# Perceiver block on one core: where the weights' low parts are made, what is loaded first, and how the rows are stored

## Chip, cores and metric

One core of one Trainium2 chip runs the whole program in one launch. The metric is the device time of that launch in microseconds (us). A run shows the launch's time; a profiled execution shows in addition its span, from the first to the last recorded instruction.

## What is computed

The reference is a block of three layers on `x` of 128 batches x 32 rows x 256 columns, all float32:

```python
x = x + xattn(layernorm(x), ctx)      # 257 keys for each batch
x = x + retention(layernorm(x))       # a scan over the 32 rows
x = x + ffn(layernorm(x))             # 8 experts, 3 of them for each batch
# ffn: the router picks 3 of 8 experts for each batch b from the mean of its 32 rows
#      out[b] = sum over the 3 picks e of w[b,e] * (gelu(x[b] @ Wa[e]) @ Wb[e])
#      Wa: 8 x 256 x 1024   Wb: 8 x 1024 x 256   tanh-approximated gelu
```

## The kernel before

**Stages.** `attention` computes the first layer and most of the second. `middle` (L652 on) finishes the second, makes the normalised rows turned into columns (`xnT`, 256 features on 2 x 128 partitions, 4096 columns plus a pad), and plans the router. `experts` (L981 on) runs the feed-forward layer. `finish` (L1314 on) turns the sum back into rows, adds the rows of the second layer and stores them. Between `middle` and `experts` there is no barrier: each engine runs through its own instruction list, held only by semaphores.

**The tiles of `experts`.** The jobs (batch, expert) are sorted by expert into 36 tiles. `ORDER` (L34) gives them: `S` tiles of 4 jobs (128 columns), `B` tiles of 16 jobs (512 columns), `M` tiles of 8 jobs (256 columns), as `S`, six times `BBS`, seven `B`, nine `M`, `S`. B and M tiles are "wide". Each tile has its expert's 2 MB of weights loaded by itself, in four parts of 512 KB: part 0 and 1 are the halves of `Wa`, 2 and 3 those of `Wb`. `PARTS` (0, 2, 1, 3) is the order in which they are handled.

**High and low parts.** S tiles multiply in float32. Wide tiles split every operand in a rounded high part and the rest, the low part, and sum three products (`TERMS`). ScalarE makes the high part of a weight part (`high_w`, L1127), and a subtraction on 128x1024 elements makes the low part (`lo_part`, L1045): on GpSimd for parts 0, 2, 1 and on VectorE for part 3 of every wide tile. All of this is done one wide tile ahead, in two sets of buffers. The raw landing buffers exist once, so the load of a part for the next tile waits on SyncE until the low part of the present one is made.

**One wide tile.** It has 8 chunks of 128 hidden features. TensorE runs `up(t, fc)` (L1256, 6 matmuls) and `down(t, fc-2)` (L1283, 6 matmuls) by turns; the last two `down` of the tile before come after `up` of chunk 0 and 1. ScalarE runs the gelu of a chunk twice (L1154 to the high part, L1155 in place), VectorE subtracts (`h_lo`, L1219), and `down` waits for that. Behind chunk 2 to 5 VectorE adds the tile before into `acc`, one job at a time (`combine`, L1183), at addresses that it has read into registers ahead of chunk 0 (`registers`, L1056: one load of the plan and some steps for each job, on VectorE's own instruction sequencer, marked DVEq). ScalarE makes `x_hi` of the next tile behind chunk 2 and the four `high_w` behind chunks 3 to 6. VectorE makes `x_lo` (L1198) behind chunk 4 and its one `lo_part` behind chunk 7. GpSimd, after its three `lo_part`, gathers the columns of the tile after next (`gather`, L1064).

**The beginning.** `middle` on VectorE ends with the router's plan and, behind it, the jobs' weights (L961 to L971), spread over 128 partitions as `wide`. SyncE waits for the plan of the first two tiles, then loads tile 0 in four parts, tile 1 in four parts, and then copies `xnT` to `acc` (`seed`, L732, 4 MB from SBUF to SBUF in two transfers), on which the first `combine` waits. TensorE multiplies the jobs' weights out (`slot_weights`, L804) in tile 1, after the last `down` of tile 0, and ScalarE copies them (L840). ScalarE's list begins with `x_hi` of tile 1, ahead of the gelu of tile 0.

**The end.** Rows lie in memory as batch x 32 + row. `finish` handles 128 consecutive rows at a time (4 batches x 32 rows, one row to a partition): TensorE turns 128 columns of `acc` (L83, `acc` is the loaded operand), VectorE adds the rows of the second layer (L1346), which were stored by `middle` and read back (L1093), and SyncE stores 512 KB at a time (L1351).

Of the kernel before, what the change touches and what calls it, by code (L numbers as in the profile page):

```python
# [13 lines left out]
P = 128  # L14
# [611 lines left out]
def middle(nc, new, m, psum, x3_out):  # L626
# [53 lines left out]
    job_ready, mean_copied, h_done, hid_ready, lg_done, nmx_ready, ex_ready, picked_ready, pos_done, \  # L680
        first_ready, first_done, hot_ready, wide_ready, w_done, col_done, v = (
            sem("o_" + n) for n in ("job_ready", "mean_copied", "h_done", "hid_ready", "lg_done", "nmx_ready", "ex_ready",
                                    "picked_ready", "pos_done", "first_ready", "first_done", "hot_ready", "wide_ready",
                                    "w_done", "col_done", "steps"))
    m.plan_ready, m.w_copied, m.xn_copied, m.w_done = sem("plan_ready"), sem("w_copied"), xn_copied, w_done
# [5 lines left out]
    x3_out_c = x3_out.rearrange("p (j i) d -> p j i d", i=NCH)  # L691
    xnT_c = xnT[:, :, PAD:].rearrange("p c (j i n) -> p c j i n", j=C, i=NCH)
    ON_DVE = (0, NCH // 2, NCH - 1)
# [27 lines left out]
    def on_sp(sp):  # L721
        for i in range(NCH):
            wait_x3(sp, i)
            sp.dma_start(x3_out_c[:, :, i, :], x_c[:, :, i, :]).then_inc(m.x3_stored, 16)
        sp.wait_ge(m.x3_stored, 16 * NCH)
        sp.wait_ge(xn_copied, 2 * NCH)

    def seed(sp):

        sp.wait_ge(pads_made, 2)  # L730
        for dc in range(DC):
            sp.dma_start(m.acc[:, dc, PAD:], xnT[:, dc, PAD:]).then_inc(m.acc_seeded, 16)  # L732

# [108 lines left out]
    def on_dve(dve):  # L842
# [123 lines left out]
        done(dve.reduce_sum(weight_k[:, :], pick_weight[:, :, :], AX.X))  # L966
        dve.wait_ge(col_done, 1)
        to_plan(m.plan, psCol, NSLOT)
        for k in range(TOP):
# [4 lines left out]

    return Stage(on_pool, on_sp, on_pe, on_act, on_dve, seed=seed, slot_weights=slot_weights, copy_weights=copy_weights)

# [4 lines left out]
def experts(nc, new, m, psum, wa, wb, x3_out, route):  # L981
# [85 lines left out]
    def on_sp(sp):  # L1067
        def load(t):
            plan, at = plan_of(sp, t)
            e = sp.value_load(plan[1:2, ds(at, 1)], min_val=0, max_val=E - 1)  # L1070
            w, s = wide_of(t), own_of(t)
            for k in PARTS:
                if is_wide(t):
                    wait_for(sp, w_lo[k], w)
                    dst, landed = part_of(k, raw_a, raw_b), w_in[k]
                else:
                    if s > 0:
                        before = [u for u in range(t) if not is_wide(u)][-1]
                        sp.wait_ge(down_done, downs(before))
                    dst, landed = part_of(k, own_a, own_b), own_in[k]  # L1080
                src = wa[ds(e, 1), :, k * FF // 2:(k + 1) * FF // 2] if k < 2 else \
                    wb[ds(e, 1), (k - 2) * FF // 2:(k - 1) * FF // 2, :]
                sp.dma_start(dst, src.rearrange("e (c p) f -> p (e c) f", p=P)).then_inc(landed, 16)

        for t in range(TILES):
            load(t)
            if t == 1:
                route.parts["seed"](sp)

        last = WIDE[-1]  # L1090
        sp.wait_ge(down_done, downs(WIDE[-2]))
        for i in range(4):
            sp.dma_start(m.x3_back_rows[:, i * NG // 4 * D:(i + 1) * NG // 4 * D].rearrange("p (g d) -> p g d", d=D),  # L1093
                         x3_out[:, i * NG // 4:(i + 1) * NG // 4, :]).then_inc(m.x3_back[i], 16)

    def on_pool(pool):
        POOL = mybir.EngineType.Pool

        def gather_own(t):
            if own_of(t) > 0:  # L1100
# [12 lines left out]
        for k in (2, 3):  # L1113
            lo_part(pool, 0, k)
        gather_wide(1, SIZE["B"])
        for w, t in enumerate(WIDE):
            if w + 1 < len(WIDE):
                set_free(pool, w + 1)
                for k in PARTS[0:3]:
                    lo_part(pool, w + 1, k)  # L1120
            if t + 1 < TILES and not is_wide(t + 1):
                gather_own(t + 1)
            if w + 2 < len(WIDE):
                gather_wide(w + 2, size(WIDE[w + 2]))

    def on_act(act):
# [29 lines left out]

        high_x(0)
        for fc in range(FC):
            gelu_own(0, fc)
            if fc >= 4:  # L1160
                high_w(0, PARTS[fc - 4])
        route.parts["copy_weights"](act)
        for t in range(1, TILES):
            if not is_wide(t):
                for fc in range(FC):
                    gelu_own(t, fc)
                continue
            w = wide_of(t) + 1
            for fc in range(FC):
                gelu_wide(t, fc)  # L1170
                if w < len(WIDE) and fc == 2:
                    high_x(w)
                if w < len(WIDE) and 3 <= fc < 7:
                    high_w(w, PARTS[fc - 3])

    def on_dve(dve):
# [12 lines left out]
        def begin_combine(t):  # L1189
            if t == 0:  # L1190
                dve.wait_ge(m.acc_seeded, 16 * DC)
                dve.wait_ge(m.w_copied, 1)
            dve.wait_ge(down_done, downs(t))
# [8 lines left out]
        dve.wait_ge(m.xn_copied, m.xn_copies)  # L1202
        gather(dve, DVE, WIDE[0], cols, half, half).then_inc(cols_rest, 1)
        low_x(0)
        for k in (0, 1):
            lo_part(dve, 0, k)
        for t in range(1, TILES + 1):
# [20 lines left out]

    def on_pe(pe):
# [64 lines left out]
        for t in range(TILES):  # L1294
            other = t > 0 and is_wide(t) != is_wide(t - 1)
            for fc in range(FC):
# [3 lines left out]
                if t > 0 and fc == 1 and other:  # L1300
                    down(t - 1, FC - 2)
                    down(t - 1, FC - 1)
                    if t == 1:
                        route.parts["slot_weights"](pe)
                if fc >= 2:
# [7 lines left out]
def finish(nc, new, m, psum, out_v):  # L1313
# [34 lines left out]
    def on_sp(sp):  # L1348
        for i in range(STEPS):
            sp.wait_ge(summed, 2 * i + 2)  # L1350
            sp.dma_start(out_v[:, i * G:(i + 1) * G, :], x3_of(i).rearrange("p (g d) -> p g d", d=D)) \  # L1351
                .then_inc(m.x3_stored, 16)
# [31 lines left out]
def program(nc, x, context, x_wq, x_wkv, a_wq, a_wk, a_wv, w1, b1, w2, b2, wa, wb, out):  # L1384
    m = Shared()
    with ExitStack() as whole:
# [20 lines left out]
        with ExitStack() as own:  # L1407
            work = experts(nc, Room(nc, own, whole), m, psum, wa, wb, out_rows, route)
            end = finish(nc, Room(nc, own, whole), m, psum, out_rows)
            stages = (route, work, end)  # L1410
# [52 lines left out]
```

## Time and profile before

| | us |
|---|---|
| runs of the kernel before (three) | 945.32, 942.77, 944.88; median 944.88 |
| the profiled execution, its own time | 943.0 |
| its span | 941.1 |
| TensorE busy | 872.7 (93% of the span) |
| VectorE busy | 531.3 (56%) |
| ScalarE busy | 537.6 (57%) |
| GpSimd busy | 398.6 (42%) |

In the page the stages stand one behind the other: `attention` to about 281 us, `middle` to about 327, `experts` to 923, `finish` to 941. TensorE is busy nearly throughout `experts`; the 7% of the span in which it is not lie mostly in `middle`, at both ends of `experts` and in `finish`.

### The profile page before, as it was taken

Reading aid. Unit: us, or ns where it says so; the run is one execution under the profiler, and the core shown is the slowest. Engines: PE = TensorE matmul, PEld = TensorE weight load, DVE = VectorE, ACT = ScalarE, POOL = GpSimd, SP = SyncE. Lnnn points to the kernel's source line nnn. Section 1 sums busy time; section 2 is a strip of 40 time slices with the busy share of each in tenths; the row PEclk is TensorE's granted clock in tenths of the full one; section 3 lists DMA queues with packets and bytes.
Section 4 is the critical chain, followed back from the end, with each engine's and each line's share of the span. In section 5 each row is a group of like instructions: output and inputs, shape, how many; then the busy total and the mean of one; then the engine's idle time right before and its main releaser. Section 6 shows DMA issues by size and latency. Waiting matters only on the chain.

```text
span 941.1 us, 20456 instructions
## 1 busy us (share of the span) xinstructions
PE 872.7 (93%) x5882; PEld 732.2 (78%) x5882; DVE 531.3 (56%) x1367; ACT 537.6 (57%) x1063; POOL 398.6 (42%) x710
## 2 busy tenths in 40 slices
PE   6799999999973589999999999999999999999995
PEld 4577778777842378888888888888888888899995
DVE  2466666666649734536354545444466655677755
ACT  4365656666624646465656556464666666677750
POOL 3122222222217345454543535252555554578840
PEclk9999999999985779999999999999999999999999
DMA  8844454444203196252534243432223333355595
GB/s 286 266 153 151 151 152 153 149 158 162 83 1 134 57 394 221 91 179 91 171 99 146 102 135 112 136 107 74 89 90 107 100 109 102 124 179 162 160 296 192
DMA packets 97977, 137.01 MB, mean 146 GB/s; under 512 B 4066, under 2 KB 62562, under 8 KB 97634
## 3 DMA queue, kind: packets, MB, share of 16 engines
q1 hardware_dynamic: 97890, 136.00, 44.5%
q8 instruction: 36, 0.59, 0.3%
q14 instruction: 51, 0.42, 0.1%
HBM read 123.41 MB, written 8.39 MB: 140 GB/s over the span
## 4 chain that ended last, share of the span: by engine, by line
PE 63%; DVE 4%; issue 2%; ACT 0%; DVEq 0%; ACTq 0%
PE pair L1283 28%; PE pair L1256 27%; PE pair L1290 3%; PE pair L1265 3%; DVE x_rows L1346 1%; DVE bn L861 1%; DVE ret_q L852 1%; PE pair L83 1%; PE pair L749 0%; DVE pool_w L873 0%; DVEq L1056 0%; PE pair L741 0%; ACT ret_q L812 0%; DVE bn L865 0%; DVE x_all L856 0%
## 5 line engine op out<-in xcount | busy, mean ns | idle before, releaser
L1219 DVE TENSOR_TENSOR h_lo<-pair,h_hi 128x512 fp32r<-128x512 f32 (+1 forms) x224 | 132.2, 601 | 230.3 <-ACT pair L1155 226.4
L1045 POOL TENSOR_TENSOR wa_lo<-raw_a,wa_hi 128x1024 fp32r<-128x1024 f32 x54 | 136.9, 2535 | 211.1 <-ACT wa_hi L1127 211.1
L1154 ACT ACTIVATE h_hi<-pair 128x512 fp32r<-128x512 f32 (+1 forms) x224 | 118.6, 529 | 165.4 <-PE pair L1256 164.5
L1283 PE MATMUL pair<-h_hi,wb_hi 128*128 128x512 f32 (+1 forms) x448 | 160.4, 358 | 8.7 <-issue 8.7
L1256 PE MATMUL pair<-x_hi,wa_hi 128*128 128x512 f32 (+1 forms) x448 | 160.2, 357 | 0.0
L1256 PE MATMUL pair<-x_lo,wa_hi 128*128 128x512 f32 (+1 forms) x448 | 159.1, 355 | 0.0
L1283 PE MATMUL pair<-h_lo,wb_hi 128*128 128x512 f32 (+1 forms) x448 | 159.1, 355 | 0.0
L1256 PE MATMUL pair<-x_hi,wa_lo 128*128 128x512 f32 (+1 forms) x448 | 159.0, 355 | 0.0
L1283 PE MATMUL pair<-h_hi,wb_lo 128*128 128x512 f32 (+1 forms) x448 | 159.0, 355 | 0.0
L1155 ACT ACTIVATE pair<-pair 128x512 f32<-128x512 f32 (+1 forms) x224 | 118.0, 527 | 0.0
L1183 DVE SCALAR_TENSOR_TENSOR acc<-pair,slot_w,acc 128x64 f32 x408 | 90.6, 275 | 33.9 <-PE pair L1290 27.2
L1064 POOL COPY cols<-xnT 128x64 f32 x368 | 82.1, 276 | 48.5 <-issue 48.5
L1283 PEld LDWEIGHTS pair<-h_hi,wb_hi 128*128 128x128 f32 x448 | 84.7, 189 | 22.5 <-issue 10.6
L1256 PEld LDWEIGHTS pair<-x_hi,wa_lo 128*128 128x128 f32 x448 | 84.7, 189 | 12.0
L1283 PEld LDWEIGHTS pair<-h_hi,wb_lo 128*128 128x128 f32 x448 | 84.6, 189 | 11.9
L1256 PEld LDWEIGHTS pair<-x_lo,wa_hi 128*128 128x128 f32 x448 | 84.7, 189 | 11.5
L1256 PEld LDWEIGHTS pair<-x_hi,wa_hi 128*128 128x128 f32 x448 | 84.7, 189 | 11.5
L1283 PEld LDWEIGHTS pair<-h_lo,wb_hi 128*128 128x128 f32 x448 | 84.7, 189 | 11.4
L1045 POOL TENSOR_TENSOR wb_lo<-raw_b,wb_hi 128x1024 fp32r<-128x1024 f32 x29 | 80.5, 2779 | 14.1 <-ACT wb_hi L1127 14.1
L237 POOL TENSOR_SCALAR var_eps_b<-bn2b 128x1 f32<-128x1 f32 x32 | 7.1, 223 | 172.2 <-issue 87.6
L83 PE MATMUL pair<-ident,acc 128*128 128x128 f32 x576 | 74.2, 274 | 3.7 <-DVE acc L1183 1.7
L411 ACT ACTIVATE xnT<-pair 128x512 f32<-128x512 f32 x96 | 53.9, 597 | 29.2 <-PE pair L83 29.2
(203 smaller groups left out, 1388.6 us busy)
## 6 DMA issues: line engine op xcount, KB each, us to landing
acc<-in_ctx_dram SPq DMA_DIRECT2D x32, 1024.0 KB
raw_a<-in_L_ffn_Wa_dram SPq DMA_DIRECT2D x56, 512.0 KB, 3.6
raw_b<-in_L_ffn_Wb_dram SPq DMA_DIRECT2D x56, 512.0 KB, 3.9
own_a<-in_L_ffn_Wa_dram SPq DMA_DIRECT2D x16, 512.0 KB, 5.7
own_b<-in_L_ffn_Wb_dram SPq DMA_DIRECT2D x16, 512.0 KB, 6.6
x_all<-in_x_dram SPq DMA_DIRECT2D x8, 512.0 KB, 7.0
xnT<-in_ctx_dram SPq DMA_DIRECT2D x32, 128.0 KB
out_dram<-x_all SPq DMA_DIRECT2D x8, 512.0 KB, 3.0
```

Source lines behind the costliest of these rows:

```text
L83: return pe.transpose(out, rows, identity)
L411: copy = lambda o, i: act.activation(o, i, ACT.Copy)
L1045: eng.tensor_tensor(part_of(k, wa_s[q][1], wb_s[q][1]), part_of(k, raw_a, raw_b), part_of(k, wa_s[q][0], wb_s[q][0]).bitcast(F32), ALU.sub ...
L1064: last = eng.tensor_copy(dst[:, :, (first + j) * T:(first + j + 1) * T], m.xnT[:, :, ds(v[j], T)])
L1154: act.activation(h_s[fc % 4][0][:, 0:n], hidden, ACT.Gelu_apprx_tanh).then_inc(gelu_done, 1)
L1155: act.activation(hidden, hidden, ACT.Gelu_apprx_tanh).then_inc(gelu_done, 1)
L1183: last = dve.scalar_tensor_tensor(out=m.acc[:, :, ds(v[j], T)], in0=psZ_both[t % 2][:, :, j * T:(j + 1) * T], scalar=m.slot_w[:, slot_of(t ...
L1219: dve.tensor_tensor(lo, psH[fc % 4][:, 0:size(t) * T], hi.bitcast(F32), ALU.subtract).then_inc(h_lo, 1)
L1256: last = pe.matmul(out, wa_s[q][a][:, dc, fc * P:(fc + 1) * P], x_s[q][b][:, dc, 0:n], start=(k == 0), stop=(k == DC * len(TERMS) - 1))
L1265: last = pe.matmul(out, own_a[:, dc, fc * P:(fc + 1) * P], cols_s[:, dc, :], start=(dc == 0), stop=(dc == DC - 1))
L1283: last = pe.matmul(psZ[r][dc][:, 0:n], wb_s[q][a][:, fc, dc * P:(dc + 1) * P], h_s[fc % 4][b][:, 0:n], start=(fc == 0 and k == 0), stop=(f ...
L1290: last = pe.matmul(psZ[r][dc][:, 0:n], own_b[:, fc, dc * P:(dc + 1) * P], own_h[fc % 4][:, :], start=(fc == 0), stop=(fc == FC - 1))
```

## The change

- **Low parts.** GpSimd makes none any more. VectorE makes all four of a wide tile behind chunks 2, 4, 6 and 7, `x_lo` moves from chunk 4 to 3, and ScalarE's `high_w` moves from chunks 3, 4, 5, 6 to 1, 3, 4, 5.
- **Loads.** The parts of tiles 0 and 1 are loaded interleaved: 0.0, 0.1, 0.2, 1.0, 0.3, 1.2, 1.1, 1.3 (tile.part). Both experts' numbers are read before the first load.
- **Seed.** It moves into SyncE's part of `middle`, ahead of all loads of weights, in four transfers: the first six of eight chunks of `xnT` as soon as they are there, the rest after.
- **Jobs' weights.** VectorE computes them behind its first gather, no longer ahead of it. TensorE multiplies them out in tile 0, behind the `up` of chunk 7. ScalarE begins with the gelu of tile 0, makes `x_hi` behind its chunk 2, two `high_w` behind chunks 5 and 7, and two after the copy of the jobs' weights.
- **End.** `finish` takes, for each of the 32 row numbers, that row of all 128 batches: a batch stands on a partition, columns of `acc` are read 32 apart, and a store of 512 KB writes 4 consecutive rows (4 KB) of a batch from a partition. The rows of the second layer are read back in the same way, 8 consecutive rows for each partition.

```diff
-        sp.wait_ge(xn_copied, 2 * NCH)
-    def seed(sp):
-        sp.wait_ge(pads_made, 2)
-        for dc in range(DC):
-            sp.dma_start(m.acc[:, dc, PAD:], xnT[:, dc, PAD:]).then_inc(m.acc_seeded, 16)
+        sp.wait_ge(pads_made, 2)
+        for i0, i1 in ((0, NCH - 2), (NCH - 2, NCH)):
+            sp.wait_ge(xn_copied, 2 * i1)
+            for dc in range(DC):
+                sp.dma_start(acc_c[:, dc, :, i0:i1, :], xnT_c[:, dc, :, i0:i1, :]).then_inc(m.acc_seeded, 16)
+        sp.wait_ge(m.x3_stored, 16 * NCH)
...
+    HIGH_AT, LOW_AT, LOW_X_AT = (1, 3, 4, 5), (2, 4, 6, 7), 3
...
+        own, first = expert_of(0), expert_of(1)
+        for t, e, k in ((0, own, 0), (0, own, 1), (0, own, 2), (1, first, 0), (0, own, 3), (1, first, 2), (1, first, 1),
+                        (1, first, 3)):
+            load(t, e, k)
...
-            sp.dma_start(m.x3_back_rows[:, i * NG // 4 * D:(i + 1) * NG // 4 * D].rearrange("p (g d) -> p g d", d=D),
-                         x3_out[:, i * NG // 4:(i + 1) * NG // 4, :]).then_inc(m.x3_back[i], 16)
+            sp.dma_start(m.x3_back_rows[:, i * T // 4 * D:(i + 1) * T // 4 * D].rearrange("p (t d) -> p t d", d=D),
+                         x3_out[:, i * T // 4:(i + 1) * T // 4, :]).then_inc(m.x3_back[i], 16)
...
-        for k in (2, 3):
-            lo_part(pool, 0, k)
         gather_wide(1, SIZE["B"])
         for w, t in enumerate(WIDE):
-            if w + 1 < len(WIDE):
-                set_free(pool, w + 1)
-                for k in PARTS[0:3]:
-                    lo_part(pool, w + 1, k)
...
-        high_x(0)
         for fc in range(FC):
             gelu_own(0, fc)
-            if fc >= 4:
-                high_w(0, PARTS[fc - 4])
+            if fc == 2:
+                high_x(0)
+            if fc in (5, 7):
+                high_w(0, PARTS[fc // 2 - 2])
         route.parts["copy_weights"](act)
+        for k in PARTS[2:]:
+            high_w(0, k)
...
-                if w < len(WIDE) and 3 <= fc < 7:
-                    high_w(w, PARTS[fc - 3])
+                if w < len(WIDE) and fc in HIGH_AT:
+                    high_w(w, PARTS[HIGH_AT.index(fc)])
...
+        route.parts["slot_values"](dve)
         low_x(0)
-        for k in (0, 1):
+        for k in PARTS:
             lo_part(dve, 0, k)
...
-                if fc == 4 and w < len(WIDE):
+                if fc == LOW_X_AT and w < len(WIDE):
                     low_x(w)
-                if fc == 7 and w < len(WIDE):
-                    lo_part(dve, w, PARTS[3])
+                if fc in LOW_AT and w < len(WIDE):
+                    lo_part(dve, w, PARTS[LOW_AT.index(fc)])
...
-                    if t == 1:
-                        route.parts["slot_weights"](pe)
+                if t == 0 and fc == FC - 1:
+                    route.parts["slot_weights"](pe)
...
+    by_batch = m.acc[:, :, PAD:].rearrange("p c (b t) -> p c b t", t=T)
...
-                        o, c = g * D + dc * P, PAD + (i * G + 2 * h + g) * P
-                        last = turn(pe, psum[2 * (i % BUF) + h][:, o:o + P], m.acc[:, dc, c:c + P], m.ident[:, :])
+                        o, t = g * D + dc * P, i * G + 2 * h + g
+                        last = turn(pe, psum[2 * (i % BUF) + h][:, o:o + P], by_batch[:, dc, :, t], m.ident[:, :])
```

## Rows read from the trace of the kernel before

**Rows 1.** Windows: busy us of each engine (instructions), granted clock, DMA share, GB/s.
```profile
470.00:795.00 325.00, 325.00 (x1565) 273.80 (x1564) 168.42 (x372) 193.90 (x319) 152.52 (x261) 1.00 0.34 107
817.30:905.30 88.00, 82.18 (x672) 80.99 (x672) 66.05 (x127) 65.33 (x147) 69.98 (x78) 1.00 0.58 181
```

**Rows 2.** The chain of waits in the M tiles: start us, us, what.
```profile
804.53 0.99 issue
...
854.28 0.72 PE pair L1256 x6
854.99 0.85 issue
855.85 0.95 PE pair L1283 x6
...
905.32 0.83 issue
```

**Rows 3.** Timeline of VectorE, same M tile: start us, us, instructions [idle before].
```profile
852.05 3.36 DVE L1045 TENSOR_TENSOR wb_lo<-raw_b,wb_hi 128x1024 fp32r<-128x1024 f32 x1
855.33 1.07 DVE L1219 TENSOR_TENSOR h_lo<-pair,h_hi 128x256 fp32r<-128x256 f32 x3
856.33 0.46 DVE L1183 SCALAR_TENSOR_TENSOR acc<-pair,slot_w,acc 128x64 f32 x2
```

**Rows 4.** Timeline of GpSimd and of ScalarE, same M tile.
```profile
851.90 2.43 POOL L1045 TENSOR_TENSOR wa_lo<-raw_a,wa_hi 128x1024 fp32r<-128x1024 f32 x1
...
853.88 0.38 ACT L1155 ACTIVATE pair<-pair 128x256 f32<-128x256 f32 x1
```

**Rows 5.** Line L1056 on VectorE's sequencer, 848:858 and 796:806: ns, first and last start.
```profile
L1056 DVEq FUSED_REGOPS  x8: 183/183/190, 852.4 to 854.3; - x8
...
L1056 DVEq TENSOR_LOAD <-plan x1: 599/599/599, 851.7 to 851.7; - x1
...
L1056 DVEq FUSED_REGOPS  x16: 183/183/190, 800.6 to 804.7; - x16
```

**Rows 6.** Timeline of VectorE and GpSimd in a B tile.
```profile
669.42 1.22 DVE L1045 TENSOR_TENSOR wb_lo<-raw_b,wb_hi 128x1024 fp32r<-128x1024 f32 x1
...
669.28 3.95 POOL L1064 COPY cols<-xnT 128x64 f32 x16 [1.98 <-issue]
```

**Rows 7.** Timeline at the start of the experts: TensorE, SyncE's queue, ScalarE.
```profile
330.96 2.90 PE L1265 MATMUL pair<-cols_s,own_a 128*128 128x128 f32 x12 [3.89 <-DMA own_a<-in_L_ffn_Wa_dram]
...
326.94 0.40 SPq L1083 DMA_DIRECT2D own_a<-in_L_ffn_Wa_dram  x1
...
320.95 2.04 ACT L818 ACTIVATE xnT<-pair 128x512 f32<-128x512 f32 x4
...
334.09 1.06 ACT L1127 ACTIVATE x_hi<-cols 128x1024 fp32r<-128x1024 f32 x1 [9.59 <-DVE cols L1064]
```

**Rows 8.** Windows at the start of the experts; columns as in Rows 1.
```profile
328.30:339.60 11.30, 7.14 (x33) 6.87 (x34) 3.83 (x15) 2.26 (x7) 1.87 (x11) 0.52 1.04 359
339.60:349.40 9.80, 8.93 (x57) 7.81 (x56) 4.33 (x3) 6.36 (x12) 5.72 (x2) 1.00 1.03 429
```

**Rows 9.** The chain of waits in tiles 0 and 1.
```profile
336.58 0.85 PE pair L1265 x4
...
340.59 0.45 PE pair L1265 x4
...
348.53 0.97 issue
```

**Rows 10.** Timeline of the end.
```profile
924.62 7.21 PE L83 MATMUL pair<-ident,acc 128*128 128x128 f32 x64 [1.73 <-DVE acc L1183]
925.38 9.66 DVE L1346 TENSOR_TENSOR x_rows<-pair,x_rows 128x512 f32<-128x512 f32 x16 [0.82 <-PE pair L83]
```

**Rows 11.** Window of the last stores; columns as in Rows 1.
```profile
927.70:940.00 12.30, 4.12 (x38) 3.89 (x36) 7.34 (x13) 0.00 (x0) 0.00 (x0) 0.86 1.03 340
```

**Rows 12.** Line L852, one input read 32 elements apart: ns min/median/max, first and last start.
```profile
L852 DVE TENSOR_TENSOR ret_q<-ret_q,pair x8: 1189/1211/1221, 281.7 to 303.4; 128x1024 f32<-128x1024 f32 x8
```

More of the change, by code:

```diff
@@ L680, in middle @@
     job_ready, mean_copied, h_done, hid_ready, lg_done, nmx_ready, ex_ready, picked_ready, pos_done, \
-        first_ready, first_done, hot_ready, wide_ready, w_done, col_done, v = (
+        first_ready, first_done, hot_ready, wide_ready, w_done, col_done, v, v_late = (
             sem("o_" + n) for n in ("job_ready", "mean_copied", "h_done", "hid_ready", "lg_done", "nmx_ready", "ex_ready",
                                     "picked_ready", "pos_done", "first_ready", "first_done", "hot_ready", "wide_ready",
-                                    "w_done", "col_done", "steps"))
+                                    "w_done", "col_done", "steps", "late_steps"))
     m.plan_ready, m.w_copied, m.xn_copied, m.w_done = sem("plan_ready"), sem("w_copied"), xn_copied, w_done
@@ L691, in middle @@
     x3_out_c = x3_out.rearrange("p (j i) d -> p j i d", i=NCH)
-    xnT_c = xnT[:, :, PAD:].rearrange("p c (j i n) -> p c j i n", j=C, i=NCH)
+    xnT_c, acc_c = (t[:, :, PAD:].rearrange("p c (j i n) -> p c j i n", j=C, i=NCH) for t in (xnT, m.acc))
     ON_DVE = (0, NCH // 2, NCH - 1)
@@ L958, in on_dve, with slot_values, done @@
                 to_plan(m.plan_first, psFirst, FIRST)
+        dve.wait_ge(col_done, 1)
+        to_plan(m.plan, psCol, NSLOT)
+    def slot_values(dve):
+        n = [0]
+        def done(ins):
+            n[0] += 1
+            ins.then_inc(v_late, 1)
+            dve.wait_ge(v_late, n[0])
+        by_rank = lambda t: t.unsqueeze(1).to_broadcast([P, TOP, E])
         dve.wait_ge(ex_ready, 1)
@@ L966, in on_dve @@
         done(dve.reduce_sum(weight_k[:, :], pick_weight[:, :, :], AX.X))
-        dve.wait_ge(col_done, 1)
-        to_plan(m.plan, psCol, NSLOT)
         for k in range(TOP):
@@ L973, in on_dve @@
                 .then_inc(wide_ready, 1)
-    return Stage(on_pool, on_sp, on_pe, on_act, on_dve, seed=seed, slot_weights=slot_weights, copy_weights=copy_weights)
+    return Stage(on_pool, on_sp, on_pe, on_act, on_dve, slot_values=slot_values, slot_weights=slot_weights, copy_weights=copy_weights)
 PIECES = SIZE["S"]
@@ L1067, in on_sp, with expert_of, load @@
     def on_sp(sp):
-        def load(t):
+        def expert_of(t):
             plan, at = plan_of(sp, t)
-            e = sp.value_load(plan[1:2, ds(at, 1)], min_val=0, max_val=E - 1)
+            return sp.value_load(plan[1:2, ds(at, 1)], min_val=0, max_val=E - 1)
+        def load(t, e, k):
             w, s = wide_of(t), own_of(t)
-            for k in PARTS:
[L1073 to L1086, printed above, removed]
-            if t == 1:
-                route.parts["seed"](sp)
+            if is_wide(t):
+                wait_for(sp, w_lo[k], w)
+                dst, landed = part_of(k, raw_a, raw_b), w_in[k]
+            else:
+                if s > 0:
+                    before = [u for u in range(t) if not is_wide(u)][-1]
+                    sp.wait_ge(down_done, downs(before))
+                dst, landed = part_of(k, own_a, own_b), own_in[k]
+            rows = wa[ds(e, 1), :, k * FF // 2:(k + 1) * FF // 2] if k < 2 else \
+                wb[ds(e, 1), (k - 2) * FF // 2:(k - 1) * FF // 2, :]
+            sp.dma_start(dst, rows.rearrange("e (c p) f -> p (e c) f", p=P)).then_inc(landed, 16)
+        own, first = expert_of(0), expert_of(1)
+        for t, e, k in ((0, own, 0), (0, own, 1), (0, own, 2), (1, first, 0), (0, own, 3), (1, first, 2), (1, first, 1),
+                        (1, first, 3)):
+            load(t, e, k)
+        for t in range(2, TILES):
+            e = expert_of(t)
+            for k in PARTS:
+                load(t, e, k)
         last = WIDE[-1]
@@ L1190, in begin_combine @@
             if t == 0:
-                dve.wait_ge(m.acc_seeded, 16 * DC)
+                dve.wait_ge(m.acc_seeded, 16 * 2 * DC)
                 dve.wait_ge(m.w_copied, 1)
@@ L1302, in on_pe @@
                     down(t - 1, FC - 1)
-                    if t == 1:
-                        route.parts["slot_weights"](pe)
+                if t == 0 and fc == FC - 1:
+                    route.parts["slot_weights"](pe)
                 if fc >= 2:
@@ L1350, in on_sp @@
             sp.wait_ge(summed, 2 * i + 2)
-            sp.dma_start(out_v[:, i * G:(i + 1) * G, :], x3_of(i).rearrange("p (g d) -> p g d", d=D)) \
+            sp.dma_start(out_v[:, i * G:(i + 1) * G, :], x3_of(i).rearrange("p (t d) -> p t d", d=D)) \
                 .then_inc(m.x3_stored, 16)
@@ L1407, in program @@
         with ExitStack() as own:
-            work = experts(nc, Room(nc, own, whole), m, psum, wa, wb, out_rows, route)
-            end = finish(nc, Room(nc, own, whole), m, psum, out_rows)
+            work = experts(nc, Room(nc, own, whole), m, psum, wa, wb, out, route)
+            end = finish(nc, Room(nc, own, whole), m, psum, out)
             stages = (route, work, end)
```

## The prediction

> **What bounds the kernel now.** I read the page's engine shares first, then the table of windows by stage, then the chain of waits, and engine timelines only where the chain has holes. In a long stretch of B and S tiles, 470 to 795 us, TensorE is busy 325.00 of 325.00 us, at full granted clock; in the M tiles, 817.3 to 905.3, it is busy 82.18 of 88.00 [rows 1]. So VectorE, ScalarE and GpSimd can be relieved in the B tiles as much as one likes: it buys nothing there. What can be bought lies in three places.
>
> *The M tiles.* The chain has one hole in each of the nine, always ahead of the first `down` of a tile: 0.99 us in the first, 0.83 to 0.85 in the eight others, and the group behind a hole takes 0.95 instead of 0.72 [rows 2]. A hole has the name "issue", so its releaser has to be looked for: the first `down` needs the first `h_lo`. VectorE makes that at 855.33, right behind a `lo_part` of 3.36 us [rows 3], while ScalarE had its input ready at 853.88 + 0.38 = 854.26 [rows 4]. The `lo_part` is so long because GpSimd began one at 851.90, 0.15 ahead, and held on until about 854.3 [rows 4]; what is left, 854.3 to 855.4, is about what a `lo_part` takes beside no other, 1.22 us [rows 6]. The two don't share, one waits. (GpSimd's short copies do no such harm: 16 of them overlap that 1.22 and are themselves stretched to 3.95 [rows 6].)
>
> *The start of the experts.* TensorE waits for tile 0's first part until 330.96 [rows 7]; ScalarE, whose list begins with `x_hi`, stands idle until 334.09 for gathered columns [rows 7], so that tile 0's gelu comes late, at TensorE's lower clock level of 1.2 GHz (0.85 us for a group that later takes 0.45 [rows 9]); and at 348.53 TensorE waits 0.97 for tile 1's first `h_lo`, as ScalarE had stood waiting for the jobs' weights. Meanwhile the DMA engines are full: 359 GB/s on weights, then 429 on the seed [rows 8].
>
> *The end.* VectorE's adds take 9.66 us from 925.38, TensorE's turns 7.21 beside them [rows 10], but the stores end last: full DMA engines at 340 GB/s from 927.7 to 940.0 [rows 11], one more us to the span's end at 941.1.
>
> **The change, part by part.** The sum starts at the profiled execution's own 943.0 (span 941.1, 1.9 around it), which is 1.9 below the median of 944.88.
>
> *M tiles, -8.4.* Without GpSimd's subtraction the last `lo_part` runs 852.05 to 853.27. Late next are the register loads of the coming `combine`: they start when VectorE's sequencer has passed its last wait (851.7) and the last of eight ends about 854.5 [rows 5]; they ran beside the long `lo_part` and were hidden by it. Then `h_lo` could start at 854.55 instead of 855.33. From `h_lo`'s start to the `down` were 855.85 - 855.33 = 0.52, so `down` could start at 855.07, where TensorE arrives at 854.99 [rows 2]. Moreover ScalarE makes no high part behind chunk 6 now, so chunk 7's gelu, which opens the register loads, comes some 0.3 sooner. The hole closes: eight holes of 0.83 and 0.23 of slow start each give 8 x 1.06 = 8.4. The first M tile keeps its hole: there 16 registers for a B tile are read, until past 804.7 [rows 5], and that is not touched.
>
> VectorE must hold the pace. A chunk has 2 x 0.72 = 1.44 us [rows 2]. Its work: `h_lo` 1.07/3 = 0.36, two adds 0.46 [rows 3], `lo_part` 1.22, `x_lo` of 512 elements 0.61 (half of that). Chunks 2 to 7 take 2.04, 1.43, 2.04, 0.82, 1.58, 1.58: the lag over the pace is 0.60, 0.59, 1.19, 0.57, 0.71, 0.85. From the end of an `up` to its `down` are four groups, 2.88; gelu takes about 0.7 (twice 0.38, overlapped [rows 4]) and the 0.52 comes off, so 1.66 of lag is free. ScalarE adds up to 0.5 of its own where a gelu pair (0.7) and a high part (about 1.06, as `x_hi` of the same size [rows 7]) share a chunk: 1.7 at the worst chunk if the two lags added in full, less as VectorE starts at the later of the two. It fits, without much over. In all VectorE has 8 x 0.36 + 4 x 0.46 + 0.61 + 4 x 1.22 = 10.2 of 11.5 us. In the B tiles the chunk is about twice as long, and the cover is ample. Loads of raw parts wait for low parts that come at about the same chunks as before: nothing. Bounds of this term: 0 to -9.5 (first hole too).
>
> *Start, -1.2.* The seed is now ahead of the weights in the same queue. Its first pair (three quarters of 4.19 MB) can go at the latest when the last four turned copies start, 320.95, the second when they end, 323.0 [rows 7]; data run about 1.4 us behind an issue (326.94 [rows 7] to 328.3, where the full stretch of [rows 8] begins). Between 340 and 429 GB/s [rows 8, 11] (its runs of 3 KB and 1 KB lie between those rows') the seed's data end between 331.8 and 334.7; less where the first pair leaves early: I take 331. Weights then flow 2.7 later than now (328.3): the first part lands at 333.6 instead of 330.96. Reading the second expert's number first is hidden behind that; without the seed it would cost the one reading, under 1 us. From there tiles 0 and 1 are shorter. Now 348.53 + 0.97 - 330.96 = 18.5 pass until tile 1's first `down`. Off come the 1.5 in which TensorE waits for ScalarE at its `x_hi` (end of the first 12 matmuls 333.86 to 335.4), and the 0.97: 16.1. Some seven groups run at 0.85 [rows 9]; TensorE no longer pauses behind its first matmuls, so the clock may rise sooner; none or three groups, 0 to -1.4, I take -1.4, as the pause is the only thing that I see hold it. 333.6 + 14.7 = 348.3 against 349.5. The six `slot_weights` matmuls only move; their inputs on VectorE (some ten small operations, about 3 us) are needed at about 341 and lie in its idle time; bare, they would cost those 3. What is queued behind them there, `x_lo`, waits for `x_hi` anyway. All four low parts of tile 1 now come to VectorE ahead of its first `h_lo`. The last two high parts follow the copy of the jobs' weights (about 343.5), 1.06 each, and the last low part 1.3 behind: near 347, `h_lo` 0.7 more, against 348.3, so no wait; where the copy comes 1 later, it costs that much. Bounds: -3.9 (seed delays nothing) to +3.0 (334.7, clock no sooner).
>
> *End, -1.5.* Runs of 4 KB for 1 KB in the stores. Nearest rows: 340 with 1 KB [rows 11], 429 with long runs from SBUF to SBUF [rows 8]. 4.19 MB at 385, the middle, take 10.9 instead of 12.3: -1.5; at 429, 9.8: -2.5, where VectorE's 9.66 nearly binds. At 340: 0. The rows read back are there in time either way: VectorE's wait ahead of its adds is for TensorE [rows 10]. The Trainium skill has a rule against this term ("DMA: Bandwidth & Descriptors", "Where 436 GB/s comes from"): transfers with HBM are bound at some 358 GB/s, and only SBUF to SBUF by the 435 of the fabric. By it the store would take an estimated 11.7, -0.6, and the total would be 0.9 higher; the weights' 359 agrees with it.
>
> The turns now load `acc` 32 elements apart. They take 7.21/64 = 0.113 and may take 9.66/64 = 0.151 before VectorE waits. No row shows TensorE reading so. The nearest is VectorE, with one input 32 apart: 1.21 for 1024 elements [rows 12], no more than 1.22 for contiguous ones [rows 6]. I take 0; the other end is a rival.
>
> Sum: 943.0 - 8.4 - 1.2 - 1.5 = 931.9, and 933.8 from the median. I forecast 933.
>
> **Rivals.**
> 1. *The hole stays.* VectorE's register loads wait for the queue ahead of them (now a `lo_part` more), or the lags add up, and the first `h_lo` is as late as now. For: the register loads stand late next by only 0.08. Against: at 851.7 they began while an `h_lo` had just started and a `lo_part` stood behind it, so they run ahead of the queue. Then 943.0 - 2.7 = 940.3, from the median 942.2. Chance 0.14.
> 2. *Turns at half speed.* 0.225 each: TensorE ends at 924.6 + 14.4 = 939.0, the last add at 939.8, its store some 3.4 later (1.2 of data, 2.2 for issue and landing), 943.2: +2.1 for -1.5, in all 935.5, from the median 937.4. Chance 0.13.
> 3. *Turns at a quarter of the speed or worse*, the one case on the slow side: 0.45 each ends at 924.6 + 28.8 + 4.2 = 957.6, +16.5; in all 949.9, from the median 951.8. The end is at 924.6 + 64 turns + 4.2, so the whole is slower than before from (941.1 + 9.6 - 928.8)/64 = 0.34 each, three times the time now. The row of VectorE speaks against it, being another engine and memory. Chance 0.08.
>
> The Trainium skill speaks for the last two ("SBUF — State Buffer", "Door 1: The DMA port swizzle"): lines are 16 bytes, and every access that goes to a new line pays, so four float32 are as far as one strides for free; it would hit each element of `acc`. No run here shows its size.
>
> **How the numbers follow.** The forecast has 0.61; 0.04 is left for a term that I don't see. About 0.3% (2.8 us) is what a measurement of this kernel tells from no change. Forecast, rival 2 and part of rival 1 are faster: 0.79; most of rival 1 is the same, 0.11; rival 3 and the unseen are slower, 0.10. Low end: 8.4, 3.9 and 2.5 together give 928.2 from the profile; I go to 928.5. High end 941: rival 2 with the worse start, and the better half of rival 1.
>
> **What would show it.** Right: no "issue" piece at tile starts in the M tiles but the first; `lo_part` on VectorE at 1.2 to 1.5 everywhere; TensorE's first matmul of tile 0 later than 331 yet tile 1's first `down` before 349.5 (less what the earlier stages shift); stores above 360 GB/s; L83 at 64 in about 7.2 us. Wrong: `h_lo` idle until the register steps end; L83 busy far over 9.66; a hole ahead of other `down` groups, which would be VectorE's lag.

## The result, and the profile after

Before 944.56 us (942.18 to 946.06, 10 runs), after **940.38 us** (936.61 to 941.28, 10 runs): ratio 0.9954, 95% interval 0.9940 to 0.9968. Faster by 4.2, where 11.9 were forecast. The profiled spans are 941.1 and 938.7.

One thing has to come off first: the plan, which nothing in the change makes later, came later in this execution. VectorE's `plan_first` in the timelines, before and after:

```profile
325.61 0.23 DVE L914 SCALAR_TENSOR_TENSOR plan_first<-pair,plan_scale,plan_pad 2x20 int32<-2x20 f32 x1
```
```profile
327.96 0.23 DVE L912 SCALAR_TENSOR_TENSOR plan_first<-pair,plan_scale,plan_pad 2x20 int32<-2x20 f32 x1
```

That is 2.35 us. In the experiments the row stands anywhere between 325.65 and 328.30, and where the code ahead of it is that of before (e2, e3, e9) between 325.89 and 327.91, so I count every stage from it ("net"). The marks of the table are `plan_first`, tile 0's first matmul, tile 1's first `down`, the first M tile's first `down`, the last M tile's, and the span's end. They are read from the chains of waits; where TensorE doesn't wait ahead of a mark, the chain's piece starts up to 0.16 behind the first matmul itself. Each row adds up to its span.

| kernel | plan | to first matmul | to tile 1's `down` | to M tiles | eight M tiles | to the end |
|---|---|---|---|---|---|---|
| before | 325.61 | 5.35 | 18.54 | 456.02 | 100.63 | 34.95 |
| after | 327.96 | 11.59 | 15.71 | 456.10 | 93.31 | 34.03 |
| e1 | 328.30 | 5.85 | 16.90 | 460.72 | 93.34 | 34.09 |
| e2 | 326.03 | 5.06 | 18.83 | 457.42 | 93.35 | 35.01 |
| e3 | 325.89 | 5.15 | 18.77 | 456.02 | 100.73 | 34.24 |
| e4 | 326.71 | 11.33 | 16.21 | 456.01 | 100.66 | 35.18 |
| e5 | 326.37 | 15.52 | 15.43 | 456.06 | 93.33 | 33.99 |
| e7 | 328.29 | 5.75 | 17.18 | 456.07 | 93.34 | 34.07 |
| e8 | 326.65 | 5.82 | 15.03 | 457.33 | 93.32 | 34.15 |
| e9 | 327.91 | 5.33 | 18.51 | 457.35 | 93.33 | 34.87 |
| e10 | 326.28 | 5.76 | 16.82 | 457.21 | 93.35 | 33.58 |
| e11 | 325.65 | 5.72 | 15.08 | 456.07 | 93.32 | 33.96 |
| e12 | 327.72 | 5.68 | 15.47 | 456.23 | 93.32 | 33.98 |
| e13 | 326.14 | 5.71 | 27.18 | 457.04 | 93.35 | 34.38 |

The change's sum in it: first matmul +6.24, from there to tile 1's `down` -2.83, up to the M tiles +0.08, M tiles -7.32, end -0.92: -4.75. With the plan's +2.35 it is the -2.4 between the spans; the medians, -4.2, lie near the sum without it.

**The start.** The chain of waits of after, answering to [rows 7, 9]:

```profile
331.55 7.87 DMA own_a<-in_L_ffn_Wa_dram
339.42 0.14 issue
339.55 2.90 PE pair L1279 x12
...
355.26 1.36 PE pair L1297 x6
```

The first part's load, issued once both experts' numbers were read, takes 7.87 us; before it took 4.0 (issue at 326.94, matmul at 330.96 [rows 7]). Ahead of it in the queue is the seed, in the windows of after (columns as in [rows 1]):

```profile
323.00:335.00 12.00, 2.52 (x14) 1.23 (x14) 6.30 (x31) 3.73 (x7) 0.77 (x4) 0.59 1.01 301
335.00:337.00 2.00, 0.00 (x0) 0.00 (x0) 1.79 (x12) 0.00 (x0) 1.52 (x8) 0.50 0.94 204
337.00:339.00 2.00, 0.00 (x0) 0.00 (x0) 1.10 (x5) 0.00 (x0) 0.00 (x0) 0.50 1.03 363
```

The DMA engines are busy (shares 1.01 and 0.94), yet move 301 and then 204 GB/s until 337; the same bytes went at 429 when the seed stood behind the weights [rows 8].

**The M tiles.** The chain, answering to [rows 2]:

```profile
810.02 1.34 issue
811.36 0.95 PE pair L1297 x6
...
834.65 0.16 issue
834.81 0.95 PE pair L1297 x6
...
858.10 0.75 PE pair L1297 x6
...
904.67 0.75 PE pair L1297 x6
```

Six of the eight holes are gone and two are 0.16 long; the first M tile's has grown. VectorE in the tile of [rows 3], and all its low parts (count, busy us, mean ns):

```profile
855.11 1.28 DVE L1056 TENSOR_TENSOR wb_lo<-raw_b,wb_hi 128x1024 fp32r<-128x1024 f32 x1
857.38 0.76 DVE L1233 TENSOR_TENSOR h_lo<-pair,h_hi 128x256 fp32r<-128x256 f32 x2 [0.99 <-ACT pair L1165]
...
L1056 DVE TENSOR_TENSOR wb_lo<-raw_b,wb_hi 128x1024 fp32r<-128x1024 f32 x56 | 68.9, 1230 | 0.6 <-ACT wb_hi L1137 0.6
```

The 3.36 of before is 1.28. Now `h_lo` starts when the last of the eight register steps (last start 857.1, 0.18 long) has ended: late next, as forecast. (The bracket names ScalarE because the row joins two chunks; the gelu of the first of them ended at 855.92.) In the two tiles with a hole of 0.16 a pause of some 0.4 us falls among these steps (867.18 to 867.62) or behind the last of them (833.83 to 834.29); here they follow each other within 0.1. What makes that pause isn't shown.

**The end.** The turns' weight loads before and after, TensorE's turns (us, mean ns) and VectorE's adds, answering to [rows 10]:

```profile
L83 PEld LDWEIGHTS pair<-ident,acc 128*128 128x128 f32 x64 | 7.0, 141 | 1.9 <-DVE acc L1183 1.9
...
L83 PEld LDWEIGHTS pair<-ident,acc 128*128 128x128 f32 x64 | 7.3, 194 | 1.9 <-DVE acc L1196 1.9
L83 PE MATMUL pair<-ident,acc 128*128 128x128 f32 x64 | 7.5, 278 | 1.7 <-DVE acc L1196 1.7
...
L1361 DVE TENSOR_TENSOR x_rows<-pair,x_rows 128x512 f32<-128x512 f32 x16 | 9.7, 679 | 0.9 <-PE pair L83 0.9
```

The windows of the rows read back and of the stores (columns as in [rows 1]):

```profile
906.00:915.00 9.00, 9.00 (x78) 9.00 (x77) 3.48 (x13) 3.84 (x12) 0.00 (x0) 1.00 1.01 425
926.00:936.00 10.00, 4.40 (x40) 4.21 (x38) 7.41 (x13) 0.00 (x0) 0.00 (x0) 0.84 1.01 402
936.00:937.00 1.00, 0.00 (x0) 0.00 (x0) 0.00 (x0) 0.00 (x0) 0.00 (x0) 0.50 0.31 115
937.00:938.00 1.00, 0.00 (x0) 0.00 (x0) 0.00 (x0) 0.00 (x0) 0.00 (x0) 0.50 0.06 25
```

Strided turns take 7.5 us for 7.21, the adds 9.7 as before. Stores reach 402 GB/s for 340 [rows 11] and fill the DMA engines until 936, 2.6 us behind VectorE's last add (923.75 + 9.66 = 933.41). Then most engines run dry: a share of 0.06 is one engine of sixteen, which moves 25 GB/s alone until 938. So one late engine, and not VectorE, ends the stores, in e3 as well (0.06 from 939 to 940); why it is late isn't shown.

### The profile page after: what moved, and what is told of

It is laid out like the page before. It is cut to its first block, busy times and chain, and to the rows that moved or that the text cites. A ratio compares the mean times of both kernels' runs of the same rounds, so it can differ in the third digit from the quotient of the medians.

```text
span 938.7 us, 20432 instructions
## 1 busy us (share of the span) xinstructions
PE 873.8 (93%) x5882; PEld 734.9 (78%) x5882; DVE 578.9 (62%) x1450; ACT 539.5 (57%) x1063; POOL 201.9 (22%) x627
## 4 chain that ended last, share of the span: by engine, by line
PE 63%; DVE 4%; DMA 1%; issue 1%; ACT 0%; SPq 0%; DVEq 0%; ACTq 0%
PE pair L1297 28%; PE pair L1270 28%; PE pair L1279 3%; PE pair L1304 3%; DVE x_rows L1361 1%; DVE bn L859 1%; DVE ret_q L850 1%; DMA own_a<-in_L_ffn_Wa_dram 1%; PE pair L83 1%; PE pair L747 0%; DVE pool_w L871 0%; PE pair L739 0%; ACT ret_q L810 0%; DVE bn L863 0%; DVE x_all L854 0%
## 5 line engine op out<-in xcount | busy, mean ns | idle before, releaser
L1075 POOL COPY cols<-xnT 128x64 f32 x368 | 100.6, 327 | 453.3 <-issue 453.3
L1270 PEld LDWEIGHTS pair<-x_hi,wa_lo 128*128 128x128 f32 x448 | 84.7, 189 | 11.9
L1297 PEld LDWEIGHTS pair<-h_hi,wb_lo 128*128 128x128 f32 x448 | 84.6, 189 | 11.9
L83 PE MATMUL pair<-ident,acc 128*128 128x128 f32 x576 | 75.7, 277 | 4.5 <-DMA xnT<-in_ctx_dram 2.8
L1056 DVE TENSOR_TENSOR wa_lo<-raw_a,wa_hi 128x1024 fp32r<-128x1024 f32 x56 | 69.3, 1238 | 3.3 <-ACT wa_hi L1137 3.2
L83 PEld LDWEIGHTS pair<-ident,acc 128*128 128x128 f32 x576 | 66.9, 150 | 5.7 <-DMA xnT<-in_ctx_dram 2.3
L1056 DVE TENSOR_TENSOR wb_lo<-raw_b,wb_hi 128x1024 fp32r<-128x1024 f32 x56 | 68.9, 1230 | 0.6 <-ACT wb_hi L1137 0.6
```

The costliest lines, as they stand in the source:

```text
L83: return pe.transpose(out, rows, identity)
L1056: eng.tensor_tensor(part_of(k, wa_s[q][1], wb_s[q][1]), part_of(k, raw_a, raw_b), part_of(k, wa_s[q][0], wb_s[q][0]).bitcast(F32), ALU.sub ...
L1075: last = eng.tensor_copy(dst[:, :, (first + j) * T:(first + j + 1) * T], m.xnT[:, :, ds(v[j], T)])
L1270: last = pe.matmul(out, wa_s[q][a][:, dc, fc * P:(fc + 1) * P], x_s[q][b][:, dc, 0:n], start=(k == 0), stop=(k == DC * len(TERMS) - 1))
L1297: last = pe.matmul(psZ[r][dc][:, 0:n], wb_s[q][a][:, fc, dc * P:(dc + 1) * P], h_s[fc % 4][b][:, 0:n], start=(fc == 0 and k == 0), stop=(f ...
```

## The experiments

Medians, with the ratio to the kernel before and its interval; the stages are in the table.

**e1: the early seed undone.** The changed kernel, its seed taken out of `middle` and put behind the loads of tiles 0 and 1:

```diff
-        for i0, i1 in ((0, NCH - 2), (NCH - 2, NCH)):
...
             load(t, e, k)
+        route.parts["seed"](sp)
```

(the seed of before: two transfers of whole rows).

> The changed kernel with the seed put back behind the loads of tiles 0 and 1, in two transfers of whole rows; nothing else is undone. Theory (the early seed, at some 300 and 205 GB/s in runs of 3 KB and 1 KB, holds the queue until 336.6 and with it tile 0's first part): the first part lands at about 331 net of what the earlier stages shift, tile 1's first `down` starts at 346.7 to 348.3 (the 15.7 us behind the first matmul stay, or its own weights, sixth in the queue, end it), so 4.6 to 6.2 us less than the changed kernel: 934 to 936. Rival (the order of the loads, the second expert's number read ahead, or the later slot weights cost the time): tile 1's first `down` stays 3 us behind the kernel before, 939.5 to 941.

Measured 940.13, 0.9953 (0.9941 to 0.9966): no better than the change. That is the rival's time, but not its path. Half of the theory held: the first matmul comes 5.85 behind the plan, tile 1's `down` at 348.4 net, just past what I gave. But 4.7 us are lost behind it. ScalarE in tile 1, then the chain there:

```profile
349.54 0.61 ACT L1168 ACTIVATE pair<-pair 128x512 f32<-128x512 f32 x1
356.35 1.06 ACT L1140 ACTIVATE wa_hi<-raw_a 128x1024 fp32r<-128x1024 f32 x1 [6.19 <-DMA raw_a<-in_L_ffn_Wa_dram]
```
```profile
345.51 10.81 DMA raw_a<-in_L_ffn_Wa_dram
```

The change moved the first `high_w` from chunk 3 to chunk 1. In tile 1 it needs tile 2's first part, and that load now stands behind the seed; ScalarE, which works in order, makes no gelu meanwhile. TensorE stands idle for 2.48 us of the 4.7, and then runs from 359.3 to 362.6 at its lower clock level (granted 0.50). So, with the first `high_w` at chunk 1, the seed costs about the same at either place.

**e2, e3, e4: one part of the change alone, on the kernel before.** e2 takes the low parts, e3 the end, e4 the seed in `middle`, with the loads by tile as before:

```diff
-                if w < len(WIDE) and 3 <= fc < 7:
+                if w < len(WIDE) and fc in HIGH_AT:
...
-                lo_part(pool, w + 1, k)
```
```diff
-                        last = turn(pe, psum[2 * (i % BUF) + h][:, o:o + P], m.acc[:, dc, c:c + P], m.ident[:, :])
+                        last = turn(pe, psum[2 * (i % BUF) + h][:, o:o + P], by_batch[:, dc, :, t], m.ident[:, :])
```
```diff
+        for i0, i1 in ((0, NCH - 2), (NCH - 2, NCH)):
...
-            if t == 1:
-                route.parts["seed"](sp)
```

> The kernel before with the low parts alone changed: all of them on VectorE, spread as in the change. Theory (the holes of the M tiles were GpSimd's hold on VectorE, and nothing else of the change has a part in their going): eight M tiles take 93.3 us instead of 100.6, tile 1's first `down` within 1 us of before, total 7 us under before: 937 to 938. Rival (the gain needs the free queue or the earlier stages' shift, or the two low parts of tile 1 on VectorE delay the start): under 5 us, 940 or more.

939.21, 0.9943 (0.9931 to 0.9956), 1.2 over the theory. The M tiles give 7.28, whatever the rest does. In the stretch to the M tiles 1.40 go back, 0.35 of it the first M tile's larger hole, the rest the wait of e1: here 3.48 us of ScalarE, 0.75 of TensorE and 0.30 of slow start behind it.

> The kernel before with the end alone changed: 32 rows of a batch per partition, read back and stored with 8 KB and 4 KB runs, strided turns. Theory (stores of 4 KB runs at some 400 GB/s instead of 340, then VectorE's adds and the last store's tail end it): from the last M tile's first `down` to the end 34.0 instead of 35.0, total 0.7 to 1.2 us under before, 943.4 to 943.9, which the timing can hardly tell from none. Rival (HBM holds it at the weights' 359): under 0.6. Rival (strided turns cost): L83 longer than 7.6 us and the total above before.

943.13, 0.9989 (0.9980 to 0.9997): the theory's size, hardly to be told from none in the medians, but 0.71 in the trace. Both rivals fall: the stores go at 388 GB/s from 928 to 938, and L83 takes 7.5.

> The kernel before with the seed alone moved ahead of the weights, in chunks as in the change; loads by tile, slot weights as before. Theory: the first part lands 6 us later than 331, net of the earlier stages' shift; ScalarE's `x_hi` at 334 and the gather are then out of the way, so tile 1's first `down` is 3.5 to 6 us later than 349.5 and the total 948 to 950.5. Rival (the seed at the front is hidden behind the plan, and the other parts of the start cost the 3.4): no more than 1 us over before.

947.37, 1.0032 (1.0020 to 1.0044). First matmul 5.98 later net, 2.33 of it won back until tile 1's `down`: +3.65 in the trace, +3.1 in the medians, a little under the forecast. That alone is as much as the changed kernel's start loses (+3.41).

**e8, e9: is it ScalarE's wait?** e1 and e2, with tile 1's parts later:

```diff
+    high_at = lambda t: (4, 5, 6, 7) if t == 1 else HIGH_AT
+    low_at = lambda t: (4, 5, 6, 7) if t == 1 else LOW_AT
```

> The late seed of e1_seed_late, and in tile 1 alone the high and low parts of the next tile's weights at chunks 4 to 7 instead of 1 to 7. Theory (in e1 the whole loss behind the start was ScalarE's 6.19 us at tile 1's chunk 1 for tile 2's first part, which stood behind the seed): that wait is gone, 5 to 6 us off e1, total 934 to 936. Rival (the late seed or the late weights hold TensorE at tile 2 anyway, or VectorE waits for the seed at its first add): the same time lost a tile later, 938 or more.

934.54, 0.9898 (0.9883 to 0.9914): 5.6 off e1, as the theory had it.

> The low parts alone, as in e2_low_alone, with the same delay in tile 1 to chunks 4 to 7. Theory: e2 lost 1 to 2 us of its 7.3 at tile 1's chunk 1 in the same wait (3.48 us of ScalarE for `raw_a`, behind the seed); without it the start is as before and the whole 7.3 stays: total 936.5 to 937.5, some 2 us under e2. Rival (something else of the low parts costs at the start): as e2, 939.2.

938.24, 0.9935 (0.9921 to 0.9949): a miss. It is 1.0 under e2, for the 2 expected, with overlapping intervals, and only 0.3 in the trace behind the plan. The wait for `raw_a` is gone, but the chain has a new hole at tile 2's first `down`, as e8's has one at 369.51:

```profile
373.80 0.72 issue
374.52 1.62 PE pair L1280 x6
```

VectorE makes tile 1's last low part there only behind ScalarE's high part of chunk 7, and the register steps come behind it (VectorE is idle 4.62 ahead of the `h_lo`).

**e5, e10, e13: what makes the early seed slow, its short runs or its place?** e5 is the changed kernel with the early seed in whole rows (16 KB) behind all copies; e10 is e8 with the late seed in the change's 3 KB and 1 KB runs; e13 is e8 with whole rows between the loads of tiles 0 and 1, and with tile 0's parts in the order 0.0, 0.2, 0.1, 0.3.

```diff
+        sp.wait_ge(xn_copied, 2 * NCH)
+        for dc in range(DC):
+            sp.dma_start(m.acc[:, dc, PAD:], xnT[:, dc, PAD:]).then_inc(m.acc_seeded, 16)
```
```diff
+        for i0, i1 in ((0, NCH - 2), (NCH - 2, NCH)):
+            for dc in range(DC):
+                sp.dma_start(acc_c[:, dc, :, i0:i1, :], xnT_c[:, dc, :, i0:i1, :]).then_inc(m.acc_seeded, 16)
```
```diff
+            if t == 1 and k == 0:
+                route.parts["seed"](sp)
             load(t, e, k)
```

> The changed kernel with its early seed as two transfers of whole rows (16 KB runs) behind all sixteen copies, still ahead of the weights. Theory (the rate of short runs is what holds the queue): issued about 2 us later than the first pair of before, but at some 430 GB/s instead of 300 and 205, so the seed's data last 9.8 us instead of 14.6 and the first part lands 0.5 to 2.5 us sooner than in the changed kernel, net of the earlier stages; total 938 to 940. Rival (SBUF to SBUF ahead of the weights goes at 300 whatever the runs): the first part 3 us later, 943.

942.64, 0.9982 (0.9973 to 0.9991): the theory falls. Windows of e5 over the seed, then of e10 (its 3 KB quarters, then most of its 1 KB quarter), then of e13 (the weights' beginning, the seed):

```profile
325.00:337.00 12.00, 1.57 (x6) 0.38 (x6) 6.47 (x29) 0.25 (x2) 2.25 (x12) 0.50 1.05 321
```
```profile
341.00:347.00 6.00, 6.00 (x40) 5.48 (x39) 4.63 (x4) 5.60 (x10) 4.55 (x8) 1.00 1.04 395
349.00:351.00 2.00, 2.00 (x10) 1.61 (x10) 0.94 (x2) 1.95 (x3) 0.00 (x0) 1.00 1.07 366
```
```profile
331.00:336.00 5.00, 4.16 (x23) 4.19 (x24) 4.01 (x20) 1.77 (x5) 1.48 (x8) 0.60 0.95 292
336.00:345.00 9.00, 5.21 (x41) 4.85 (x39) 1.23 (x1) 0.73 (x4) 1.03 (x6) 1.00 1.03 432
```

> The kernel of e8_late_parts_later, with the late seed cut as in the change: 3 KB and 1 KB runs instead of whole rows of 16 KB, at the same place behind the weights. Theory A (length of run sets the rate: 300 and 205 GB/s): the seed's stretch lasts some 14.5 us instead of 9.8, tile 2's first part lands 4 to 5 us later than in e8, and 2 to 4 us of that reach the end: 937 to 938. Theory B (e5 showed 289 GB/s with whole rows too; the place, an idle queue with nothing ahead, sets the rate): 3 KB runs go at over 390 here, only the 1 KB quarter is slower, and the total stays within 1.5 us of e8's 934.5.

934.94, 0.9911 (0.9895 to 0.9928), within 0.4 of e8: theory A falls.

> The kernel of e8_late_parts_later with the seed, in whole rows, moved between the loads of tile 0 and of tile 1. Theory B of e10 (behind weights in the queue the seed goes at its 426 GB/s, at the head of an empty queue at 289): with four parts ahead of it and four behind, 400 GB/s or more in the seed's stretch; tile 0 starts as in e8 and tile 1 some 6 to 9 us later than in e8. Theory A' (early in this stretch, beside the plan's work, it is slow whatever lies ahead): about 300.

One run, 945.81, so without an interval; tile 1's `down` comes 12.0 later net than in e8, more than the 6 to 9 expected. Whole rows go at 321 at the head of the queue and at 432 with four loads ahead; runs of 3 KB go at 301 at the head and at 395 behind the weights. The windows of e5 and e13 overlap from 336 to 337, one at 321 and the other at 432, so the stretch of the program doesn't decide. For these two lengths the rate goes with what stands ahead in the queue, and the length adds little. For the 1 KB quarter the difference is smaller. It begins at 330 ahead of the weights and has 366 behind them; in e11 (below) a step of 1 KB runs goes into an idle queue at 339. The windows of the change, then of e11:

```profile
333.00:335.00 2.00, 0.00 (x0) 0.00 (x0) 0.71 (x7) 0.00 (x0) 0.00 (x0) 0.50 1.01 330
```
```profile
320.00:323.00 3.00, 1.30 (x11) 0.97 (x9) 2.34 (x13) 2.80 (x7) 0.00 (x0) 0.99 1.01 339
```

The 204 of the change is thus no rate of short runs as such; e5's whole rows fall in the seed's last 2 us, too (172 from 337 to 339). One rival stays untested. At the head of the queue TensorE was idle at a granted clock of 0.50 for most of the seed's time, behind other loads it ran at 1.00; only 1 KB runs were seen ahead of the weights at both (330 and 339). Why a transfer that starts on an idle queue stays slow for 12 us isn't shown; in the first 5 us of e13 the weights too went at 292.

**e7, e11, e12: without either loss.** In e7 the seed goes in four steps, three of them between the stores of the second layer's rows, where the queue has room, and one behind the loads:

```diff
             sp.dma_start(x3_out_c[:, :, i, :], x_c[:, :, i, :]).then_inc(m.x3_stored, 16)
+            if i % 2 and i > 1:
+                seed(sp, i // 2 - 1)
...
             load(t, e, k)
+        route.parts["seed"](sp, 3)
```

(`seed(sp, n)` waits for, and moves, chunks 2n and 2n + 1.)

> The changed kernel with the seed in four steps of two chunks: three of them between the stores of the rows, while the chunks are turned, and the last behind the loads of tiles 0 and 1. Theory (both ends of the seed's move cost: ahead of the weights it delays tile 0, behind them it delays tile 2's first part, for which ScalarE stands at tile 1's chunk 1): the first part lands at 331 to 332.5 net, tile 1's first `down` starts at 347 to 348.5 net, no wait of ScalarE over 1 us for `raw_a`; first M tile 5 to 6.5 us sooner than in the changed kernel, total 934 to 935.5. Rival (the stores and the copies are held up by the seed's steps, so that the plan comes later): no gain over the changed kernel.

935.23, 0.9903 (0.9889 to 0.9917). No wait for `raw_a`, nothing lost behind tile 1. A remainder shows at tile 0, in TensorE's timeline:

```profile
337.94 1.19 PE L1311 MATMUL pair<-own_h,own_b 128*128 128x128 f32 x4 [0.99 <-DMA own_b<-in_L_ffn_Wb_dram]
```

The change loads 0.0, 0.1, 0.2, while `down` needs 0.2 before `up` needs 0.1. e11 is e7 with 0.0, 0.2, 0.1; e12 is e8 with that order and the last high part of tile 1 at chunk 6.

```diff
-        for t, e, k in ((0, own, 0), (0, own, 1), (0, own, 2), (1, first, 0), ...
+        for t, e, k in ((0, own, 0), (0, own, 2), (0, own, 1), (1, first, 0), ...
```

> The seed in pairs as in e7, and tile 0's parts in the order of before: the first half of the down weights ahead of the second half of the up weights. Theory (in e7 TensorE waited 0.99 us for that part, and its clock stayed at the lower level until 341, seven us behind the first matmul, where e8 without the wait rose four behind it): the wait goes, tile 1's first `down` starts 1.5 to 2.5 us sooner net of the earlier stages, total 933 to 934. Rival (the second half of the up weights comes too late instead): a wait of 0.5 to 1 us at the fifth group of tile 0, 935.

**932.87**, 0.9895 (0.9879 to 0.9912), the lowest median; the interval lies clear of the change's 0.9940 to 0.9968. The chain has no wait of TensorE from the first part up to the M tiles:

```profile
331.37 2.90 PE pair L1286 x12
334.27 0.85 PE pair L1311 x4
335.12 0.85 PE pair L1286 x4
335.98 0.79 PE pair L1311 x4
336.76 0.45 PE pair L1286 x4
...
346.45 1.36 PE pair L1304 x6
```

> The late seed with tile 1's parts delayed as in e8, with tile 0's parts in the order of before, and tile 1's last high part at chunk 6 instead of 7. Theory: e8's start had no wait for the down weights by little, so the order gives it at most 0.5; the 0.73 us hole at tile 2's first `down` (VectorE behind ScalarE's last high part) goes: 933.3 to 934.3. Rival (two high parts in chunk 6 hold the gelu of chunk 7, so the hole only moves): as e8, 934.5.

933.86, 0.9895 (0.9878 to 0.9911): in the trace the hole at tile 2 is gone (456.23 for 457.33), the time can't be told from e8's.

## Why the prediction went wrong

- **The sum.** It had -11.1; the stages behind the plan give -4.75. Of the 6.35 between them 4.6 are the start, 1.1 the M tiles, 0.6 the end.
- **Start, -1.2 forecast, +3.4 measured: the step that failed.** I let the seed flow at 340 to 429, rates from stretches with a queue already full, and had the first part at 333.6, 2.7 later. It flowed at 301 and 204, and the part came 6.2 later net; the upper end of +3.0 was too low as well. From the first matmul to tile 1's `down` 15.7 passed, for 14.7 forecast and 18.5 before, but in the changed kernel that is in part luck: e4, without the edits behind it, has 16.2, as the late part alone removed TensorE's pause. e8 and e11 show the edits themselves, with an early first part: 15.0 and 15.1, where TensorE has no wait for part 0.2 (with one, in e1, e7 and e10, 16.8 to 17.2). e4 shows the loss by itself, e5, e10 and e13 that the rate came with the place in the queue more than with the runs.
- **M tiles, -8.4 forecast, -7.32 measured** (e2 alone: -7.28; -7.48 by the matmuls' own starts). The mechanism is as told: GpSimd's hold made the `lo_part` long. The size was off by what stays: two holes of 0.16 with 0.23 of slow start each, six groups of 0.75 for 0.72, together 0.96. The two holes, 0.78 of it, come with the pause of 0.4 at the register steps, which isn't explained; the steps without that pause, forecast as 0.08 late, have at most the other 0.18. Rival 1 fell, although a sign of being wrong that I had set, an `h_lo` that waits for the register steps, is there: in six tiles of eight TensorE has no wait for that `h_lo`. The first M tile's hole, "not touched", grew by 0.35.
- **What I priced at nothing.** Moving the first high part from chunk 3 to 1 had no cost in my sum. With the early seed it has none; with the late seed it costs ScalarE 6.19 us (e1). The two edits hold each other: undoing the seed alone gains nothing, and I had not seen that.
- **End, -1.5 forecast, -0.92 measured** (e3: -0.71). The rate was better than the 385 I took, 402. What the sum lacked is the tail: before, the engines were full until 940.0, 1.1 ahead of the span's end; now they are until 936, 2.7 ahead of it, and for most of that one engine works alone. The Trainium skill ("DMA: Bandwidth & Descriptors", "Where 436 GB/s comes from") has transfers with HBM bound at some 358 GB/s; here the rows were read back at 425 and stored at 402, so the measurement decides against it.
- **Strided turns.** Rivals 2 and 3 fell. The Trainium skill ("SBUF — State Buffer", "Door 1: The DMA port swizzle") says that every new 16-byte line costs. The weight loads of the turns did grow, from a mean of 141 ns to 194, but they lie beside the matmuls, and 64 turns take 7.5 us for 7.21.

## What to carry to other kernels

Here a transfer's rate went with its place in the queue more than with its shape: price a move to the head of an idle queue from a row that shows such a head, and give it a wide upper end. Before a transfer is put ahead or behind, list for both neighbours which in-order engine stands at which chunk for them; a gap between earlier stores (e7, e11) may cost neither. Price the end of a stage with its tail, not with the rate of full engines alone. When one edit is undone and nothing changes, look for a second edit that covered the same loss before the theory is given up.

## What the runs showed of the hardware

The same 4.19 MB from SBUF to SBUF in 16 KB runs took 429 and 432 GB/s behind other loads and 321 at the head of the queue, while TensorE was idle. Stores of 4 KB runs went at 402 GB/s, and then one DMA engine of sixteen worked alone until 938. Reading each weight column 32 elements apart raised a TensorE weight load from 141 to 194 ns; 64 turns took 7.5 us for 7.2. TensorE's groups in tile 0 fell from 0.85 us, its lower clock level (1.2 GHz), to 0.45 by 336.8 in e11, 5.4 us behind the first matmul and without a pause in between; before, with a pause of 1.5, by 339.7 (chain of before), 8.7 us behind. In six traces without a pause there (after, e4, e5, e8, e11, e12) it is 4.8 to 6.5 us, in six with one of 0.8 to 1.7 (before, e1, e3, e7, e9, e10) 8.0 to 9.0.
